# The second feed-forward in two groups: three batches' tiles inside the end of attention, the last batch's tiles after it

## What was changed

The second feed-forward's one group of four batches becomes two: batches 0 to 2 (3 x 4 + 7 = 19 tiles) and batch 3 (4 + 7 = 11 tiles). The tiles of the first of them are put into numbered steps of attention: four into the step of the last quad's last scaled score unit, the others into later steps of the last batch's finish and routing, eight of them behind its ranks. Their table is made in steps of the last quad, and all eight pads are issued by SyncE after the last quad's logarithms. The second weights are loaded from an earlier step. The last quad's four sums of maxima move into one step behind the first four tiles. The last batch's routing gets fewer steps, its group goes to the other copy of the table, and its tiles follow as a loop of their own. Batches 0 to 2 are gathered in that loop and stored ahead of the last batch.

```diff
-SPARE_AT = [SPARE + E * P, SPARE, SPARE]
+SPARE_AT = [SPARE + E * P, SPARE, SPARE, SPARE + E * P]
-GROUPS = [[0], [1, 2, 3], [0, 1, 2, 3]]
+GROUPS = [[0], [1, 2, 3], [0, 1, 2], [3]]
-COPY_OF = [0, 1, 1]
+COPY_OF = [0, 1, 1, 0]
-OUT_PROJ, ROUTE_NORM, ROUTE_SCORE, ROUTE_RANK = OUT_TURN + 2, OUT_TURN + 9, OUT_TURN + 11, OUT_TURN + 19
-STEPS = (BATCH - 1) * STEPS_B + ROUTE_RANK + 8
+OUT_PROJ, ROUTE_NORM, ROUTE_SCORE, ROUTE_RANK = OUT_TURN + 2, OUT_TURN + 7, OUT_TURN + 9, OUT_TURN + 13
+ROUTE_COUNT = ROUTE_RANK + 2
+LAST_STEP, LAST_BATCH = (NQ - 1) * SLOTS, (BATCH - 1) * STEPS_B
+TILES_WITH = {LAST_STEP + T_AT[-1]: 4, LAST_STEP + USUM_AT[-1]: 1, LAST_STEP + USUM_AT[-1] + 2: 2, LAST_BATCH + OUT_PROJ: 3,
+              LAST_BATCH + ROUTE_SCORE: 1, **{LAST_BATCH + ROUTE_RANK + 1 + k: 1 for k in range(8)}}
+TILES_END = max(TILES_WITH) + 1
+STEPS = TILES_END + 1
+TABLE_WITH = {LAST_BATCH - STEPS_B + ROUTE_COUNT + k: part for part, k in enumerate((2, 3, 6, 7))}
+PADS_WITH = LAST_STEP + TURN_LOG + 2
+TABLE_LAST = {LAST_BATCH + ROUTE_COUNT + k: part for part, k in enumerate((2, 3, 4, 5))}
+PADS_LAST = LAST_BATCH + ROUTE_COUNT + 3
...
+            def usums_at(g):
+                if g == LAST_STEP + USUM_AT[-1]:
+                    return [(NQ - 1, j) for j in range(BPB)]
+                return [(quad_at(g, USUM_AT[j], NQ - 1), j) for j in range(BPB) if quad_at(g, USUM_AT[j], NQ - 1) is not None]
+            def tiles_at(g):
+                first = FIRST[2] + sum(n for at, n in TILES_WITH.items() if at < g)
+                return range(first, first + TILES_WITH.get(g, int(g == TILES_END)))
+            SECOND_A = range(FIRST[2], FIRST[3])
...
             def step_pe(pe, g):
...
+                for t in tiles_at(g):
+                    if t == SECOND_A[0]:
+                        pe.wait_ge(maxed, NQ * SLOTS)
+                        pe.wait_ge(pair_a, len(TAKEN))
+                        turn_in_pe(pe, t)
+                    if t in SECOND_A:
+                        up_pe(pe, t)
+                    if t + 1 in SECOND_A:
+                        turn_in_pe(pe, t + 1)
+                    if t == SECOND_A[0] + 1:
+                        pe.wait_ge(w2_in, 16 * 2)
+                    if t - 1 in SECOND_A:
+                        down_pe(pe, t - 1)
...
             def step_act(a, g):
...
+                if g == LAST_STEP + T_AT[-1]:
+                    a.preload_act_table_set("gelu_and_others")
+                if PADS_LAST < g <= PADS_LAST + 2:
+                    pad(a, 3, [2 * (g - PADS_LAST) + e for e in range(2, 4)])
+                for t in tiles_at(g):
+                    if t in SECOND_A:
+                        gelu_act(a, t)
...
             def step_dve(v, g):
...
+                if g in TABLE_WITH:
...
+                    table_dve(v, 2, TABLE_WITH[g])
+                if g in TABLE_LAST:
...
+                    table_dve(v, 3, TABLE_LAST[g])
+                for t in tiles_at(g):
+                    if t == SECOND_A[0]:
+                        v.wait_ge(b2_in, 16 * 2)
+                        turned_in_dve(v, t)
+                    if t + 1 in SECOND_A:
+                        turned_in_dve(v, t + 1)
+                    if t - 1 in SECOND_A:
+                        result_dve(v, t - 1)
...
             def step_pool(pool, g):
...
+                for t in tiles_at(g):
+                    if t - 1 in SECOND_A:
+                        give_back_pool(pool, t - 1)
...
             def step_sp(sp, g):
...
+                if g == LAST_STEP + 20:
+                    sp.wait_ge(sums_p, NQ - 1)
+                    load_second(sp)
+                if g == PADS_WITH:
+                    pad(sp, 2, range(E))
+                    sp.wait_ge(sums_p, NQ)
+                    for t in SECOND_A[:TIN_SLOTS]:
+                        load_tile(sp, t, routing)
+                for t in tiles_at(g):
+                    if t + TIN_SLOTS in SECOND_A:
+                        load_tile(sp, t + TIN_SLOTS, routing)
+                if g == PADS_LAST:
+                    pad(sp, 3, range(E // 2))
...
-                sp.wait_ge(sums_p, NQ - 1)
-                load_second(sp)
...
-        FFN1, FFN2 = range(FIRST[0], FIRST[2]), range(FIRST[2], FIRST[3])
+        FFN1, FFN2 = range(FIRST[0], FIRST[2]), range(FIRST[3], FIRST[4])
...
         def second_dve(v):
-            for part in range(4):
-                table_dve(v, 2, part)
-            v.wait_ge(b2_in, 16 * 2)
             turned_in_dve(v, FFN2[0])
...
-            for b in range(BATCH):
-                residual_dve(v, 2, b)
+                if t - FFN2[0] in (6, 7, 8):
+                    residual_dve(v, 2, t - FFN2[0] - 6)
+            residual_dve(v, 2, BATCH - 1)
...
         def second_sp(sp):
-            pad(sp, 2, range(0, E, 2))
             for t in FFN2:
                 load_tile(sp, t, route2)
-            given_back(sp, 2)
-            for b in range(BATCH):
-                gather(sp, 2, b)
+                if t == FFN2[4]:
+                    given_back(sp, 2)
+                    for b in GROUPS[2]:
+                        gather(sp, 2, b)
+            for b in GROUPS[2]:
+                store_out(sp, b)
+            given_back(sp, 3)
+            gather(sp, 3, BATCH - 1)
+            store_out(sp, BATCH - 1)
```

More of the change, by code:

```diff
@@ L108 @@
 OUT_TURN = FINISH + STEPS_B - SLOTS + 2
-OUT_PROJ, ROUTE_NORM, ROUTE_SCORE, ROUTE_RANK = OUT_TURN + 2, OUT_TURN + 9, OUT_TURN + 11, OUT_TURN + 19
-STEPS = (BATCH - 1) * STEPS_B + ROUTE_RANK + 8
+OUT_PROJ, ROUTE_NORM, ROUTE_SCORE, ROUTE_RANK = OUT_TURN + 2, OUT_TURN + 7, OUT_TURN + 9, OUT_TURN + 13
[3 more added lines that the diff above has]
+              LAST_BATCH + ROUTE_SCORE: 1, **{LAST_BATCH + ROUTE_RANK + 1 + k: 1 for k in range(8)}}
+assert sum(TILES_WITH.values()) == TILES[2]
+TILES_END = max(TILES_WITH) + 1
[4 more added lines that the diff above has]
+PADS_LAST = LAST_BATCH + ROUTE_COUNT + 3
 def build(nc, x, wq, wk1, wk2, wv, wo, lam, wr, br, w1, b1, w2, b2, out):
@@ L175, in build @@
         trow_2 = sb("trow_2", [P, TILES[2], E + 1])
+        trow_3 = sb("trow_3", [P, TILES[3], E + 1])
+        cnt_sb = sb("cnt_sb", [P, E])
         trowf = sb("trowf", [P, max(TILES)])
@@ L234, in build @@
         tinT = carve(2 * P).rearrange("p (s d) -> p s d", d=P)
+        tge = carve(max(TILES) * E).rearrange("p (t e) -> p t e", e=E)
+        tone = carve(max(TILES) * (E + 1)).rearrange("p (t e) -> p t e", e=E + 1)
+        assert carved[0] <= (E1_SLOTS + E2_SLOTS) * E_SIZE
         carved[0] = E_SIZE
@@ L249, in build @@
         xnT_1 = carve(BATCH * SEQ).rearrange("p (s c) -> p s c", s=BATCH)
-        tge = carve(max(TILES) * E).rearrange("p (t e) -> p t e", e=E)
-        tone = carve(max(TILES) * (E + 1)).rearrange("p (t e) -> p t e", e=E + 1)
-        trow = [carve(TILES[k] * (E + 1)).rearrange("p (t e) -> p t e", e=E + 1) for k in range(2)] + [trow_2[:]]
+        trow = [carve(TILES[k] * (E + 1)).rearrange("p (t e) -> p t e", e=E + 1) for k in range(2)] + [trow_2[:], trow_3[:]]
         assert carved[0] <= E_SIZE
@@ L276, in build @@
         out_stored = sem("out_stored")
-        SET_IDENT, SET_PAD, SET_ROUTE, SET_TABLE, NSET_POOL = 3, 5, 10, 18, 34
+        SET_IDENT, SET_PAD, SET_ROUTE, SET_TABLE, NSET_POOL = 3, 5, 10, 19, 35
         def load_second(sp):
@@ L457, in build, with __init__ @@
         class Routing:
-            def __init__(self, tag, norm, first):
-                self.norm, self.first = norm, first
+            def __init__(self, tag, norm, first, copies):
+                self.norm, self.first, self.copies = norm, first, copies
                 self.score = sem(f"{tag}_score")
@@ L483, in copy_of @@
             def copy_of(self, b):
-                return self.part(b) if self.first < BATCH else 1
+                return self.copies[self.part(b)]
             def start_dve(self, v):
@@ L576, in build @@
         table = sem("ffn_table")
+        sums_read = sem("at_sums")
         padded = [sem(f"ffn_padded{k}") for k in range(len(GROUPS))]
@@ L589, in build, with count_pe @@
         x_d = sem("ffn_x")
-        def count_pe(pe, routing, k):
+        def count_pe(pe, routing, k, o):
             last = GROUPS[k][-1]
             pe.wait_ge(routing.seen, last + 2)
-            pe.matmul(bank[7][:, 256:256 + E], onesb[:], seen[:, routing.part(last), :], start=True, stop=True).then_inc(count_p, 1)
+            return pe.matmul(o, onesb[:], seen[:, routing.part(last), :], start=True, stop=True)
         TABLE_AT = (0, 2, 7, 12)
@@ L616, in table_dve @@
             tiles = slice(FIRST[k], FIRST[k] + m)
+            if part == 0 and k < 2:
+                v.wait_ge(count_p, k + 1)
+            if part == 2 and k == 2:
+                v.wait_ge(sums_read, NQ)
             if part == 0:
-                v.wait_ge(count_p, k + 1)
-                step(v.tensor_copy(cnt[:], bank[7][:, 256:256 + E]))
+                step(v.tensor_copy(cnt[:], cnt_sb[:] if k >= 2 else bank[7][:, 256:256 + E]))
```

(80 more changed lines are left out.)

## The computation

```python
x = x + 0.5 * ffn(layernorm(x))     # x: (4, 512, 128) float32
x = x + attn(layernorm(x))          # 16 heads of 8; two causal softmaxes, their difference normalised
x = x + 0.5 * ffn(layernorm(x))

def ffn(x):                         # 8 experts, F = 512; every row goes to one expert
    expert_id = argmax(x @ wr + br, axis=-1)
    h = gelu(x @ w1[expert_id] + b1[expert_id])
    return h @ w2[expert_id] + b2[expert_id]
```

## The kernel as it stood

| | before |
|---|---|
| time, median of 3 | 692.69 us |
| profiled execution | 693.55 us |
| its span | 691.4 us |
| granted TensorE clock, mean | 0.866 |
| TensorE busy | 522.6 us (76%) |
| VectorE busy | 420.9 us (61%) |
| ScalarE busy | 365.0 us (53%) |
| GpSimd busy | 359.2 us (52%) |

### One profiled run, no edit

The page is one execution under the profiler, slowest core; times in us unless marked ns, Lnnn a source line. Parts: engine busy times, 40 slices in busy tenths (PEclk is TensorE's granted clock), DMA queues, the critical chain, the costliest instruction groups (busy, mean ns, idle before and its releaser), DMA issues.

```text
span 691.4 us, 14479 instructions
## 1 busy us (share of the span) xinstructions
PE 522.6 (76%) x4786; PEld 267.9 (39%) x4786; DVE 420.9 (61%) x858; ACT 365.0 (53%) x658; POOL 359.2 (52%) x594
## 2 busy tenths in 40 slices
PE   4357697769988888798888888988788775515991
PEld 3356686622422332233232232332223231215991
DVE  6533143396765878688879388788578355451332
ACT  1213355305874765776757567747567774202661
POOL 6743252303643657465657675555655767431452
PEclk9999799957996999999999799989779995555996
DMA  7957764530320010320110321101100002316764
GB/s 217 171 131 156 165 195 140 192 118 2 128 85 17 24 41 6 126 76 18 34 39 5 103 89 36 41 5 36 55 1 7 5 2 55 114 22 152 213 176 137
DMA packets 54005, 57.62 MB, mean 83 GB/s; under 512 B 8602, under 2 KB 38330, under 8 KB 53932
## 3 DMA queue, kind: packets, MB, share of 16 engines
q1 hardware_dynamic: 47940, 47.81, 25.2%
q0 software_dynamic: 2720, 5.59, 2.8%
q10 hardware_dynamic: 3272, 3.30, 2.5%
HBM read 36.70 MB, written 19.70 MB: 82 GB/s over the span
## 4 chain that ended last, share of the span: by engine, by line
PE 42%; DVE 21%; POOL 10%; ACT 8%; DMA 8%; issue 7%; SPq 3%; ACTq 1%; DVEq 0%; POOLq 0%
DVE NM L1259 10%; PE sums L1006 7%; PE pair L694 7%; PE pair L706 6%; DVE arena L1286 5%; PE sums L1019 4%; PE pair L961 4%; PE pair L975 3%; ACT arena L1123 3%; PE pair L942 2%; POOL arena L1414 2%; POOL arena L1399 2%; DMA rows_by_expert<-arena 2%; ACT arena L1132 2%; PE pair L989 2%
## 5 line engine op out<-in xcount | busy, mean ns | idle before, releaser
L1259 DVE TENSOR_REDUCE NM<-pair 128x2 f32<-128x1024 f32 (+3 forms) x176 | 195.9, 1121 | 85.6 <-PE pair L961 85.0
L1123 ACT ACTIVATE arena<-pair 128x1024 f32<-128x1024 f32 (+1 forms) x160 | 149.5, 945 | 47.1 <-PE pair L975 43.9
L1399 POOL TENSOR_SCALAR_AFFINE_SELECT arena<-arena 128x512 f32<-128x512 f32 x128 | 92.5, 730 | 101.8 <-ACT arena L1123 83.1
L1286 DVE TENSOR_TENSOR arena<-arena 128x1024 f32<-128x1024 f32 (+1 forms) x96 | 110.5, 1155 | 18.0 <-POOL arena L1414 18.0
L1006 PE MATMUL sums<-arena,VE 128*32 128x128 f32 (+3 forms) x1024 | 102.4, 486 | 14.0 <-POOL arena L1399 11.5
L1132 ACT ACTIVATE arena<-pair 128x1024 f32<-128x1024 f32 (+1 forms) x96 | 85.1, 892 | 33.8 <-PE pair L989 26.8
L718 ACT ACTIVATE arena<-pair,B1T 128x128 f32<-128x128 f32 x212 | 60.7, 368 | 78.4 <-PE pair L694 70.6
L740 POOL DMA_INDIRECT rows_by_token<-arena,home x53 | 51.2, 967 | 93.2 <-DVE arena L735 91.1
L1414 POOL TENSOR_SCALAR_AFFINE_SELECT arena<-arena 128x256 f32<-128x256 f32 (+1 forms) x96 | 60.2, 628 | 52.2 <-ACT arena L1132 52.0
L975 PE MATMUL pair<-stack 58*128 58x128 bf16 (+3 forms) x512 | 69.6, 322 | 10.8 <-DVE NM L1259 7.9
L961 PE MATMUL pair<-stack 52*128 52x128 bf16 (+3 forms) x512 | 72.0, 331 | 2.4 <-DMA stack<-stacks 2.4
(11 more groups left out here) (196 smaller groups left out, 584.2 us busy)
## 6 DMA issues: line engine op xcount, KB each, us to landing
arena<-in_L_ffn_w_dram SPq DMA_DIRECT2D x53, 256.0 KB
stack<-stacks SPq DMA_DIRECT2D x94, 96.0 KB
stacks<-parts SPq DMA_DIRECT2D x9, 384.0 KB, 2.6
arena<-rows_by_expert SPq DMA_DIRECT2D x53, 64.5 KB, 2.8
stacks<-parts SPq DMA_DIRECT2D x11, 256.0 KB, 2.9
arena<-rows_by_token SPq DMA_DIRECT2D x7, 256.0 KB, 3.4
stacks<-parts SPq DMA_DIRECT2D x11, 128.0 KB, 3.0
X<-in_L_attn_x_dram SPq DMA_DIRECT2D x4, 256.0 KB, 3.9
```

The costliest lines, as they stand in the source:

```text
L1123: a_.activation(of_pars(st, h, len(items)), o[:, :, 0:len(items) * W], ACT.Exp).then_inc(pair_a, 1)
L1259: v.tensor_reduce(NM[:, n % 2].rearrange("p (b g i) -> p b g i", b=2, i=BPB)[:, :, at:at + m, w - 1], pair[:, AT_PAIR["s", g] % 3, :, 0:m ...
L1286: v.tensor_tensor(e1, e1, e2c, ALU.max).then_inc(u_d, 1)
L1399: return pool.affine_select(out=e, in_=e, compare_op=ALU.is_ge, fill=0.0, base=0, pattern=[[0, 4], [1, P]], channel_multiplier=-1)
```

## Timing with the edit

The kernel now needs 4.1% more time.

| | before | after |
|---|---|---|
| time, median | 698.54 us (4 runs, 690.52 to 705.67) | 720.42 us (4 runs, 716.52 to 721.41) |
| ratio, 95% interval | | 1.0406 (1.0332 to 1.0481) |
| profiled execution, span | 693.55, 691.4 us | 721.33, 719.5 us |
| tiles of the second feed-forward | 23 | 19 + 11 |

The change made the kernel 4% slower.

The account below looks back on a forecast made before the run. It took a chain of waits, then TensorE, to bound the kernel's end: maxima near 611 us, ranks 643, last group's first tile 663, 22 us of tiles, 10 us drain; span near 696, time 698 us, range 682 to 711.

Parts of the forecast that it names:

- The other way that it allowed for: Attention's end to ranks: first tile there as attention ends, later ones fit waits; chain loses some 8 us, not 27: 679 us.
- Late pads: SyncE after the last logarithms (582.4 us): eight pads end at 591.8, first tile 598.4, last two maxima near 611, 17 late.
- The 7 further tiles before the ranks are 13 us, of which I let 3 hide: Between last maxima and last batch's ranks: seven more tiles add 13 us, 3 of them hidden, putting the ranks at 643 us.
- 20 us to its first tile, 22 us for 11 tiles: Last group, behind the ranks: pads and loads only partly hidden, first tile 20 us later (663 us), then 22 us of tiles.
- Drain: Kernel's end after the last result, giving back, gathering and storing: 10 us, about 3 less since three batches are stored earlier.

## Looking back

### Why the prediction was wrong

**The main cause.** The kernel got slower because eleven of the first group's tiles were put into the serial chain of the last batch. With all of them moved behind the last batch's ranks, and nothing else changed, the kernel took 704.6 us instead of 720.42 (profiled span 699.8 instead of 719.5). From the load of the last logarithms to the rank matmuls the kernel before takes 34.2 us, the change 71.5, and the kernel with the tiles moved 33.5. In the chain the eleven tiles cost 37.9 us (657.7 against 619.8); behind it they cost 23.4 us. Part of the 37.9 is the first tile's wait for its padded rows: with the pads issued ahead of the last logarithms and the tiles left in place the stretch took 63.0 us, 8.5 less. Without that wait the eleven still cost 29.5 us there, more than behind the chain. So nothing of them was hidden in the chain's waits, though before the change TensorE is idle for half of that stretch. Before the change the windows say (window, its length, PE, PEld, DVE, ACT, POOL busy us, granted clock, DMA share, GB/s):

```profile
583.80:616.30 32.50, 15.26 (x81) 7.58 (x81) 12.33 (x33) 7.97 (x12) 12.95 (x18) 0.50 0.30 87
```

and after it, in the same stretch of the work:

```profile
588.00:657.70 69.70, 39.89 (x258) 33.47 (x259) 19.15 (x67) 21.73 (x57) 20.68 (x25) 0.67 0.31 89
```

TensorE was idle for 17 us of the 32.5, and is idle for 30 of the 69.7. The tiles filled no gap on balance: TensorE's idle time grew by 13 us.

**Point by point.** The prediction was 698 us (682 to 711); measured were 720.42. It had the mechanism, that a late tile holds the chain behind it, and the direction of most terms, and sized too small those behind the first four tiles. The other way that it allowed for, later tiles that fit into the waits once the first is there in time, is out: with the rows there in time the stretch still took 63.0 us instead of 33.5.

- *Late pads: right.* It put the end of the eight pads at 591.8 us, the first tile at 598.4 and the last maxima at 611, 17 us late. Measured 597.7, 603.4 and 615.8; counted from the last logarithms, which came 4.4 us later, the maxima were 17.2 us late. With the pads issued ahead of the logarithms the kernel took 711.23 us instead of 720.42, and the ranks came 8.5 us sooner counted from the logarithms.
- *"The 7 further tiles before the ranks are 13 us, of which I let 3 hide": the step that failed.* It priced a tile in the chain at TensorE's rate in a long row of tiles, 1.89 us, and took some as hidden. From the last maxima to the ranks they added 20.1 us (41.8 against 21.8) instead of 10. With those seven moved behind the ranks the kernel took 713.29 us, and the ranks came 20.6 us sooner counted from the last logarithms. The traces show three things that make a tile in the chain dearer than that; how the excess divides among them is not shown. A tile passes through five engines, and the next link waits on its own engine until the tile has come that far: X's addition on GpSimd started at 642.7 us, 9.15 us after its input was there, behind the third give-back. The Trainium skill (PSUM — Partial Sum Buffer, section "Engine vs sequencer instructions") says that the queues of ScalarE, VectorE and GpSimd are strict FIFO; the trace agrees, the addition starting 0.03 us after the give-back ahead of it. The chain's own waits then come on top, in full: TensorE waits 5.32 us for the finish and 7.60 us for the norm, against 3.78 and 6.11 before. And after such waits TensorE is mostly at the lower of its two clock levels, 1.2 GHz (mean granted clock 0.53 of 2.4 GHz from 642.7 to 657.7 us): a tile's first eight matmuls took 1.9 to 2.1 us five times between 603 and 660 us, against 1.06 in a long row of tiles; with all tiles in one row they did so twice.
- *"20 us to its first tile, 22 us for 11 tiles": both too small,* 23.1 and 29.0 us measured. In the 29.0, the tile whose row load was issued behind the gathers of three batches starts 3.0 us late, and the two intervals between tiles after it are together 1.6 us longer, at a granted clock of 0.62 from 694.5 to 699 us. With those gathers moved behind the loads the last group took 24.6 us; but it took 23.7 to 26.3 in other runs with them in place, so what the gathers cost in general stays open.
- *Left out:* the forecast kept the last logarithms at the kernel before's 582.4 us. The shortened routing puts batch 2's scatter ahead of the last quad's causal cuts on GpSimd. From the last but one quad's logarithms to the last quad's it is 23.3 us instead of 17.2, and 17.9 with the scatter put back late. The whole kernel did not get faster by that (722.77 us with the scatter alone put back, on another chip).
- *Drain: right,* 10 us predicted, 9.8 measured.

The sum: 4.8 us later maxima (4.4 of them there already at the last logarithms), 9.8 more to the ranks, 3.1 more to the last group, 7.0 more in it, and 0.2 less at the end make the 24.5 us between the added terms of the prediction (maxima at 611, then 32 to the ranks, 20 to the last group, 22 in it, 10 to the end: 695, which it gave as near 696) and the span of 719.5.

**What the split itself costs.** Within single traces, from the last but one quad's logarithms to the end, the change takes 157.9 us and the kernel before 128.1. Of these 29.8 us the tiles' place makes 19.8 and the early scatter 5.3; 4.7 stay for all the rest of the split, seven more tiles and eight more pads against the wait for pads and table that it hides. These are differences of single executions, and the 5.3 us did not come back in the whole kernel's time. So the split gained nothing in any placement tried: the best took 704.6 us, 2% over the kernel before (95% interval 0.7 to 3.3%).

The Trainium skill (Perfetto Trace Analysis, section "Optimization Strategy") says that interleaving stretches with different limits may improve the time. No run here shows a gain by it: what was interleaved was a row of tiles at TensorE's rate with a chain at no engine's rate, in fixed program order.

### What to carry to other kernels

An idle engine in a serial chain is not free room. Here a tile put into the chain cost 3.4 us (37.9 for eleven), and behind the chain 2.1 (23.4). What should keep work in a chain from delaying it is to put it, on every engine that the chain uses, behind the link that is next to run, with its inputs already there; no run here shows such a placement within the chain. So before moving work into a chain, look in the trace at each link's engine for what will stand ahead of it, not at the busy share; and see whether a split adds tiles (here 7 to 23) that cost more than the wait they are to hide.

### What the runs showed of the hardware that was not expected

Pads, whose address is read from a register, took 1.23 us each to issue (9.85 us for eight), and in these traces they hold compute as well as transfers. Four of the last group's pads are issued on ScalarE's queue among the tiles. With all tiles behind the ranks, ScalarE's timeline shows:

```profile
643.26 2.02 ACTq L670 DMA_DIRECT2D rows_by_expert<-rows_by_expert  x2
646.33 2.20 ACT L738 ACTIVATE arena<-pair,B1T 128x128 f32<-128x128 f32 x8 [3.04 <-issue]
...
651.01 1.88 ACTq L670 DMA_DIRECT2D rows_by_expert<-rows_by_expert  x2
653.62 2.21 ACT L738 ACTIVATE arena<-pair,B1T 128x128 f32<-128x128 f32 x8 [2.56 <-PE pair L726]
```

No gelu (L738) ran for 3.04 us beside the first two pads and for 2.56 beside the next two, where some 0.75 us pass between gelus in the row of tiles ahead, and two tiles' gelus then ran back to back. TensorE waited for them in turn, 0.50 and 0.92 us. This is part of why the 19 tiles took 46.5 us there, 2.45 us each, and not 1.89; how large a part is not shown.
